# The attention part of a graph-attention and mixture-of-experts kernel rewritten: raw x with centred weights, roots by logarithm and exponential, seven stages, routing in batches

## What was changed

It rewrites part 1 and leaves the loop of part 2. The layer norm is no longer applied to x: x itself is transposed, the weights have their mean over the input dimension taken out (`gatw_c`, `wr_c`), and the row's root scales what comes out (Wh on ScalarE, ei, ej and the logits on VectorE). The roots, formerly powers on GpSimd, are exp(-0.5 ln) on ScalarE and one Newton step on VectorE. x1 is written straight into the payload, which has six slots in place of two. Token numbers come from one iota on GpSimd, which also computes the low parts of the weights in place of VectorE. Part 1 has seven stages; each stage of a step is one round after the one before. The choice of experts and the ranks are made for two steps at once, except for the first two and last two steps, and counts are kept as running bases. Tile 0 of part 2 waits for the stores by first expert alone; those of the last two steps by second expert are issued last.

```diff
+    BATCHES = ((0,), (1,), *((n, n + 1) for n in range(2, STEPS - 2, 2)), (STEPS - 2,), (STEPS - 1,))
...
+    BT = TS * max(map(len, BATCHES))
...
-    WSLOTS, RSLOTS, YSLOTS = 3, 12, 4
+    WSLOTS, RSLOTS, YSLOTS, PSLOTS, XLOADS = 3, 12, 4, 6, 4
...
+        STAGES = 7
         def walk_part1(run):
             for n in range(STEPS + STAGES - 1):
-                run(*(Step(n - k) if 0 <= n - k < STEPS else None for k in range(STAGES)))
-        def setup_of(z):
-            return range(2 * z.n - 2, 2 * z.n) if z and 1 <= z.n <= SPLIT_STEPS else ()
+                run(n, *(n - k if 0 <= n - k < STEPS else None for k in range(STAGES)))
...
+        def setup_of(n):
+            return range(2 * n, 2 * n + 2) if 0 <= n < SPLIT_STEPS else ()
...
-            for u in range(2):
-                sp.wait_ge(s[f"sent0_{u}"], 16 * TS * (STEPS // 2))
-                sp.wait_ge(s[f"sent1_{u}"], 16 * TS * (STEPS // 2))
+            for q in range(PSLOTS):
+                sp.wait_ge(s[f"sent0_{q}"], 16 * TS * len(range(q, STEPS, PSLOTS)))
...
+            built(pool.tensor_scalar(center[:, :], ident[:, :], -1.0 / P, None, ALU.add))
...
-            def root1(st):
-                pool.wait_ge(s["var1_made"], st.n + 1)
-                pool.tensor_tensor(rstd1[:, st.u], var1[:, st.u], nhalf[:, 0], ALU.pow).then_inc(s["rstd1_made"], 1)
-            def root2(st):
-                pool.wait_ge(s["var2_made"], st.n + 1)
-                pool.tensor_tensor(rstd2[:, st.u], var2[:, st.u], nhalf[:, :, :], ALU.pow)\
-                    .then_inc(s["rstd2_made"], 1)
-            def address(st):
-                if st.late(2):
-                    pool.wait_ge(s[f"sent1_{st.u}"], 16 * TS * st.i)
-                pool.tensor_copy(pay[:, st.u, :, TOKEN].bitcast(I32), dest[:, :]).then_inc(s["dest_made"], 1)
-                pool.wait_ge(s["dest_made"], st.n + 1)
-                pool.tensor_scalar(dest[:, :], dest[:, :], float(TS * P), None, ALU.add)\
-                    .then_inc(s["dest_next"], 1)
-                pool.wait_ge(s["dest_next"], st.n + 1)
...
+            def split_low(e):
+                u = e % WSLOTS
+                pool.wait_ge(s["w_high_made"], e + 1)
+                pool.wait_ge(s["bfold_read"], e - e % 2 + 2)
+                pool.tensor_scalar(raw[:, e % 2, 0:H], raw[:, e % 2, 0:H], pcol[:, e, G_COL:G_COL + 1], None, ALU.mult)\
+                    .then_inc(s["w_scaled"], 1)
+                pool.wait_ge(s["w_scaled"], e + 1)
+                pool.tensor_tensor(weight(u, 0, 1).bitcast(F32R), raw[:, e % 2, 0:H], weight(u, 0, 0), ALU.subtract)
+                pool.tensor_tensor(weight(u, 1, 1).bitcast(F32R), raw[:, e % 2, H:WCOLS], weight(u, 1, 0), ALU.subtract)\
+                    .then_inc(s["w_split"], 1)
...
+            def send(k, b):
+                dram, col, width = KINDS[k]
+                pos = (POS0, POS1)[k]
+                for p in BATCHES[b]:
+                    for t in range(TS):
+                        row = pay[:, p % PSLOTS, t]
                         pool.indirect_dma_start(
-                            out=dram[:, :],
-                            out_offset=bass.IndirectOffsetOnAxis(ap=pay[:, st.u, t, pos:pos + 1].bitcast(I32), axis=0),
-                            in_=pay[:, st.u, t, col:col + width], in_offset=None).then_inc(s[f"sent{k}_{st.u}"], 16)
-            def run(z, a, b, c, d, e):
-                if e:
-                    send(e, range(1, TS))
-                if z:
-                    root1(z)
-                if d:
-                    address(d)
-                if b:
-                    root2(b)
-                if d:
-                    pool.wait_ge(s["xn_made"], d.n + 1)
-                    pool.wait_ge(s["x1_copied"], d.n + 1)
-                    pool.wait_ge(s["pos_made"], d.n + 1)
-                    pool.wait_ge(s["weights_made"], d.n + 1)
-                    send(d, range(1))
+                            out=dram[:, :], out_offset=bass.IndirectOffsetOnAxis(ap=row[:, pos:pos + 1].bitcast(I32), axis=0),
+                            in_=row[:, col:col + width], in_offset=None).then_inc(s[f"sent{k}_{p % PSLOTS}"], 16)
+            def run(n, A, B, C, D, E_, F, G):
+                for e in setup_of(n - 1):
+                    split_low(e)
+                if E_ is not None:
+                    if E_ >= PSLOTS:
+                        name, value = sent(1, E_ - PSLOTS)
+                        pool.wait_ge(name, value)
+                    pool.iota(pay[:, E_ % PSLOTS, :, TOKEN].bitcast(I32), pattern=[[P, TS]], base=TS * P * E_,
+                              channel_multiplier=1).then_inc(s["token_made"], 1)
+                if ends_batch(G):
+                    b = batch_of[G]
+                    pool.wait_ge(s["pos_made"], b + 1)
+                    pool.wait_ge(s["weights_made"], b + 1)
+                    pool.wait_ge(s["xn_made"], G + 1)
+                    pool.wait_ge(s["token_made"], G + 1)
+                    if b == 0:
+                        pool.wait_ge(s["pay_cleared"], 1)
+                    send(0, b)
+                    if b < len(BATCHES) - 2:
+                        send(1, b)
             walk_part1(run)
+            for b in range(len(BATCHES) - 2, len(BATCHES)):
+                send(1, b)
...
+            def roots(n, B, E_):
+                if B is not None:
+                    act.wait_ge(s["var1_made"], B + 1)
+                if E_ is not None:
+                    act.wait_ge(s["var2_made"], E_ + 1)
+                act.activation(lnvar[:, n % 2], var[:, n % 2], ACT.Ln, scale=2.0 ** -LN_DOWN).then_inc(s["ln_made"], 1)
+                act.wait_ge(s["ln_made"], n)
+                act.activation(rough[:, n % 2], lnvar[:, n % 2], ACT.Exp, bias=ln_shift[:, :], scale=-0.5)\
+                   .then_inc(s["rough_made"], 1)
...
-            def normed(c, which, to):
-                for t in range(TS):
-                    last = act.activation(to[:, t], xall[:, TS * c.n + t], ACT.Identity,
-                                          bias=shift2[:, c.u, which, t:t + 1], scale=rstd2[:, c.u, which, t:t + 1])
-                return last
...
+            def run(n, A, B, C, D, E_, F, G):
+                if 1 <= n <= STEPS + 3:
+                    roots(n, B, E_)
+                if D is not None:
+                    copy_PT(D, 0)
+                    copy_PT(D, 1)
+                if E_ is not None:
+                    act.wait_ge(s["x1T_ready"], E_ + 1)
+                    if E_ >= 1:
+                        act.wait_ge(s["logits_ready"], E_)
+                    act.copy(x1T[:, :], ps_x1T[:, :]).then_inc(s["x1T_copied"], 1)
+                if A is not None:
+                    act.wait_ge(s["xT_ready"], A + 1)
+                    if A >= 2:
+                        act.wait_ge(s["wh_ready"], A - 1)
+                    act.copy(xT[:, A % 2], ps_xT[:, :]).then_inc(s["xT_copied"], 1)
+                if C is not None:
+                    act.wait_ge(s["bias_made"], C + 1)
+                    if C >= 2:
+                        act.wait_ge(s["pT1_ready"], C - 1)
+                        act.wait_ge(s["p_made"], GS * (C - 1))
+                    exps(C, range(TS // 2))
+                    exps(C, range(TS // 2, TS))
+                if B is not None:
+                    act.wait_ge(s["rstd_made"], n)
+                    act.wait_ge(s["wh_ready"], B + 1)
+                    if B >= 3:
+                        act.wait_ge(s["O_ready"], B - 2)
+                    for t in range(TS):
+                        last = act.activation(Wh[:, B % 3, t, 0:P], ps_Wh[:, t], ACT.Copy,
+                                              scale=rstd[:, n % 4, 0, t:t + 1])
+                    last.then_inc(s["wh_copied"], 1)
+                if ends_batch(F):
+                    b = batch_of[F]
+                    act.wait_ge(s["gap_made"], b + 1)
+                    L = TS * len(BATCHES[b])
+                    act.activation(ew[:, b % 2, 0:L], dlt[:, b % 2, 0:L], ACT.Exp).then_inc(s["ew_made"], 1)
+                if E_ is not None:
+                    act.wait_ge(s["shift_made"], E_ + 1)
+                    if E_ >= PSLOTS:
                         for k in range(TOPK):
-                            act.wait_ge(s[f"sent{k}_{c.u}"], 16 * TS * c.i)
-                    normed(c, 1, pay[:, c.u, :, XN:XN + D]).then_inc(s["xn_made"], 1)
-                    act.copy(pay[:, c.u, :, X1:X1 + D], xall[:, TS * c.n:TS * (c.n + 1), :]).then_inc(s["x1_copied"], 1)
+                            name, value = sent(k, E_ - PSLOTS)
+                            act.wait_ge(name, value)
+                    for t in range(TS):
+                        row = pay[:, E_ % PSLOTS, t]
+                        last = act.activation(row[:, XN:XN + P], row[:, X1:X1 + P], ACT.Identity,
+                                              bias=shift2[:, E_ % 2, t:t + 1], scale=rstd[:, n % 4, 2, t:t + 1])
+                    last.then_inc(s["xn_made"], 1)
```

(231 more changed lines are left out.)

606 lines of the change are left out of this document (207 added, 399 removed).

## What the kernel has to compute

```
x  (32, 256, 128) f32, adj (32, 256, 256) int32          # 8192 tokens of width 128
h    = layernorm(x);  Wh = h @ W.T;  ei = Wh @ a[:128];  ej = Wh @ a[128:]
e    = leaky_relu(ei[:, :, None] + ej[:, None, :], 0.2)
x    = x + softmax(where(adj == 0, -inf, e)) @ Wh        # rows without a neighbour give 0
xt   = layernorm(x)
top2 of softmax(xt @ Wr + br) over 8 experts, their two weights normalised to sum 1
xn   = (xt - mean) * rsqrt(var + 1e-5)
y_e  = gelu((xn * ln_g[e] + ln_b[e]) @ W1[e] + b1[e]) @ W2[e] + b2[e]      # H = 512
x    = x + w_1 * y_first + w_2 * y_second
```

## Baseline

| what | before |
| --- | --- |
| time, median of 3 (lowest to highest) | 572.05 us (569.46 to 574.25) |
| profiled execution: time, span | 571.83 us, 569.8 us |
| PE, PEld busy | 424.7 us (75%), 391.5 us (69%) |
| DVE busy | 400.5 us (70%) |
| ACT busy | 390.3 us (69%) |
| POOL busy | 355.6 us (62%) |
| chain that ended last | PE 44%, POOL 24%, issue 14%, DMA 8%, DVE 5%, ACT 4% |
| part 2 | 290 us to the end, 280 us |

### Its profile

The page is one execution under the profiler, slowest core; times in us unless marked ns, Lnnn a source line. Parts: engine busy times, 40 slices in busy tenths (PEclk is TensorE's granted clock), DMA queues, the critical chain, the costliest instruction groups (busy, mean ns, idle before and its releaser), DMA issues.

```text
span 569.8 us, 12426 instructions
## 1 busy us (share of the span) xinstructions
PE 424.7 (75%) x3159; PEld 391.5 (69%) x3159; DVE 400.5 (70%) x1687; ACT 390.3 (69%) x933; POOL 355.6 (62%) x371
## 2 busy tenths in 40 slices
PE   1677776666666666620069999899999989998993
PEld 1566655555555555620059999899999979998992
DVE  3598987888888887653027777677777767777773
ACT  1458867776666677631058878788888868887881
POOL 5022377888888888776505666566663656666765
PEclk9988877777777777765569999999999999999997
DMA  6598863333333511115864667847432473485361
GB/s 199 182 303 281 295 135 114 119 116 112 119 112 113 159 59 65 68 61 170 304 199 127 187 213 209 273 137 208 136 106 83 124 245 105 133 265 175 117 211 35
DMA packets 66567, 90.79 MB, mean 159 GB/s; under 512 B 11345, under 2 KB 48887, under 8 KB 66496
## 3 DMA queue, kind: packets, MB, share of 16 engines
q1 hardware_dynamic: 55296, 67.67, 39.4%
q0 software_dynamic: 10112, 21.27, 11.0%
q10 hardware_dynamic: 1088, 1.07, 0.6%
HBM read 119.64 MB, written 36.27 MB: 274 GB/s over the span
## 4 chain that ended last, share of the span: by engine, by line
PE 44%; POOL 24%; issue 14%; DMA 8%; DVE 5%; ACT 4%; SPq 1%; POOLq 0%; DVEq 0%; ACTq 0%
PE bank L840 17%; POOL rows_by_first L536 10%; POOL rows_by_second L536 9%; PE pair L818 9%; PE hid_a L818 8%; DMA rows_by_second<-pay 3%; PE bank L807 3%; PE bank L829 2%; DMA wexp<-split_weights 2%; DMA raw<-in_L_ffn_W_dram 2%; POOL rstd L515 2%; PE bank L767 1%; PE bank L743 1%; POOL out_dram L563 1%; ACT pay L599 1%
## 5 line engine op out<-in xcount | busy, mean ns | idle before, releaser
L840 PE MATMUL bank<-hid_split,wexp 128*128 128x256 f32 x936 | 129.7, 287 | 2.7 <-DMA wexp<-split_weights 1.3
L563 POOL DMA_INDIRECT part_by_second<-sc,xall x78 | 84.7, 1086 | 66.1 <-DVE sc L1138 54.2
L840 PEld LDWEIGHTS bank<-hid_split,wexp 128*128 128x128 f32 x936 | 115.6, 189 | 3.6 <-DMA wexp<-split_weights 1.9
L563 POOL DMA_INDIRECT out_dram<-sc,xall x78 | 83.4, 1070 | 50.1 <-DVE sc L1138 35.5
L1119 DVE TENSOR_TENSOR hid_split<-ex,hid_split 128x512 fp32r<-128x512 f32 x156 | 100.1, 683 | 4.9 <-ACT hid_split L688 4.9
L688 ACT CAST hid_split<-ex 128x512 fp32r<-128x512 f32 x156 | 90.0, 640 | 0.0
L1110 DVE TENSOR_SCALAR sc<-bank,wexp 128x256 f32<-128x256 f32 x78 | 37.7, 484 | 60.9 <-PE bank L840 60.9
L536 POOL DMA_INDIRECT rows_by_first<-pay x64 | 67.2, 1051 | 18.3 <-issue 16.6
L668 ACT ACTIVATE ex<-hid_a,wexp 128x256 f32<-128x256 f32 x156 | 61.2, 476 | 20.7 <-PE hid_a L818 20.3
L536 POOL DMA_INDIRECT rows_by_second<-pay x64 | 61.6, 962 | 21.2 <-issue 21.2
L668 ACT ACTIVATE ex<-pair,wexp 128x256 f32<-128x256 f32 x156 | 61.2, 475 | 16.5 <-PE pair L818 16.4
(11 more groups left out here) (152 smaller groups left out, 849.3 us busy)
## 6 DMA issues: line engine op xcount, KB each, us to landing
wexp<-split_weights SPq DMA_DIRECT2D x78, 514.0 KB
wexp<-split_weights SPq DMA_DIRECT2D x78, 512.5 KB
xall<-rows_by_first SPq DMA_DIRECT2D x39, 260.0 KB, 2.8
adj_sb<-in_adj_dram SPq DMA_DIRECT2D x16, 512.0 KB, 5.2
split_weights<-wexp SPq DMA_DIRECT2D x8, 1024.0 KB, 5.7
xall<-rows_by_second SPq DMA_DIRECT2D x39, 132.0 KB, 2.1
xall<-part_by_second SPq DMA_DIRECT2D x39, 128.0 KB, 2.1
xall<-in_x_dram SPq DMA_DIRECT2D x16, 256.0 KB, 3.8
```

The costliest lines, as they stand in the source:

```text
L563: pool.indirect_dma_start(out=dram[:, :], out_offset=bass.IndirectOffsetOnAxis(ap=in_row(n, c, pos, 1).bitcast(I32), axis=0), in_=yw[:, n ...
L840: last = pe.matmul(ps_yT[:, 0:SLOTS], weight(weight_slot(n), 1, wpart, c).bitcast(F32R), hid_split[:, n % 2, hpart, c].bitcast(F32R), star ...
```

## Forecast, written ahead of the run

The prediction took GpSimd to bound part 1, narrowly still after the change, at 10.2 us per step; tile 0 would begin near 252 to 256 us instead of 288, part 2 keep 280 us: 572 - 34 = 538 us, range 523 to 560.

## On the chip

The kernel now needs 4.6% more time.

The changed kernel takes 599.2 us (median; 598.8 to 600.5) where the kernel before, beside it on the same chip, takes 573.15 us: ratio 1.046, 95% interval 1.039 to 1.053. It is slower. An execution more than 1.5% above the fastest one of its kernel is left out of times and ratios; of all the kernels here this concerns the profiled execution of the last experiment alone.

What follows compares the result with a forecast made beforehand.

Steps and rivals of the forecast that it cites:

- a ring of 13.8 us per step: Part 1 before the change, from 98 us: GpSimd's eight indirect stores, 10.2 us, then powers, address arithmetic and restart, 3.6 us.
- the powers and address work: GpSimd work in part 1 that the change removes: powers 2.7 us each step, address work and gaps 0.9 us.
- The other engines' 9.2 us per step: Part 1 before the change: the engines besides GpSimd were put at 9.2 to 11.4 us busy per step.
- Fourteen steps of 10.2 us: Part 1 after the first double batch: GpSimd's back-to-back stores set 10.2 us per step, ending at 253 us.
- the first double batch: Part 1: the first batch of two steps was forecast at about 110 us, ahead of the fourteen steps.
- the sum: Whole kernel: 572 us less 34 us gives 538 us, with tile 0 beginning near 252 to 256 us instead of 288.
- First store at 75 to 85 us: Start of part 1: deeper pipeline and low parts on GpSimd during DMA-busy set-up delay the first store from 69 us.
- 8 us for landing, plan and weights: Between part 1's stores and tile 0: 8 us allowed, so that tile 0 begins near 252 to 256 us.
- an unchanged part 2: Part 2, the expert loop, was forecast to keep its 280 us.
- The strongest rival: Part 1: set-up and cross-engine waits give 14.5 us per step, tile 0 31 us later, 603 us; slower had chance 0.05.

Runs made afterwards that it cites:

- the last experiment: The changed kernel with weight reload ahead of the adjacency load, low parts on VectorE, ei and ej scaled ahead of the residual: 554.6 us, 0.961 to the kernel before.

## Review

### Why the prediction was wrong

Main cause of the outcome: part 1 starts its stores 50.6 us later (first store at 119.6 us instead of 69.0 us) and wins back only 21.2 us of that up to the load of the first tile at 315.0 us, and 1.7 us behind it. About half of the late start, 23.5 us, is shown to be the way in which the set-up of the experts' weights was put into the rounds. With the set-up block of SyncE's queue ahead of the loads and the weights' low parts on VectorE again, the first store started at 96.1 us and the kernel took 575.7 us, ratio 1.002 (0.999 to 1.005) to the kernel before, in place of 599.2 us and 1.046.

- **GpSimd bounds part 1 before the change, a ring of 13.8 us per step: right.** It was also right that the powers and address work would leave it. The stores kept their cost, 1015 and 983 ns in the mean against 1051 and 962 ns. The other engines' 9.2 us per step should read 9.4 us (92 of 135 us at 13.8 us a step), which changes nothing.
- **"Fourteen steps of 10.2 us": wrong, and it is a wrong mechanism.** The prediction took busy times near 10 us for all four engines and let the slowest of them set the round. It did not follow the program order across engines. The round is a ring through two engines: attention output on TensorE, residual and statistics on VectorE with the scaling of ei and ej (the two parts of the attention scores) queued behind them, 2.9 us from the residual's start to the logits, then logits and the spreading of ej on TensorE, which waits 2.6 us a round for it. It took 12.7 us per step, so that the rate won 1.1 us a step and not 3.6 us. With ei and ej scaled ahead of the residual, that one line moved, rounds took 10.9 us, VectorE was busy for 9.8 of them, and the kernel took 574.9 us, ratio 1.000 (0.998 to 1.003). From the first double batch to the last first-choice store the sum had 133 us, and the change took 153.1 us.
- **"First store at 75 to 85 us": mis-sized by 35 to 45 us, the largest error of the sum.** The first double batch, put at about 110 us, started at 157.5 us. The prediction counted two more stages and a busy DMA; DMA was in fact idle for half of the time from 20 to 65 us. Two waits were overlooked. SyncE asked for the raw weights of a round behind an adjacency load that waited for that round's mask (VectorE's conversion of the adjacency), so that 7.1 us of loading fell into each round in full: 24.0 us a round. And GpSimd's low parts, three instructions of 1.27 to 1.56 us for each of two experts, waited for the bias fold on TensorE and held the reload up next. With the reload alone moved ahead of the adjacency load the kernel took 586.8 us (1.020) and the first store came 12.8 us earlier; with the low parts alone back on VectorE 592.9 us (1.027) and 6.3 us; with both 575.7 us (1.002) and 23.5 us, over 4 us more than the two apart, so each wait hid a part of the other.
- **The rest of the late start**, 27.1 us between 69.0 and 96.1 us, is about the size of the two further rounds that the seven stages put ahead of the first store, at 12.7 us each. That this is its cause is an estimate from the traces and not shown; a pipeline of fewer stages was not tried.
- **"8 us for landing, plan and weights", and an unchanged part 2: near enough.** From the last first-choice store to tile 0's load the change takes 4.4 us, and part 2 differed by 1.7 us; both made the kernel faster than the sum had it.
- **The strongest rival was the outcome.** It laid 603 us to set-up and the waits between engines, at an even 14.5 us a round, with tile 0 starting 31 us later. The measured 599.2 us come from three rounds of 24.0 us in set-up and about 12.7 us each from then on, and tile 0's load starts 29.4 us later. The causes that it named are those found; that its even rate gives nearly the same time is luck. Its chance of 0.05 was far too low for a change that moves every stage of a kernel and whose waits had not been walked through.

That ranks are made for two steps at once, for which GpSimd waits, is not a cause: with batches of one step the kernel took 603.4 us, ratio 1.048 (1.043 to 1.053). With all three repairs together (the reload ahead of the adjacency load, the low parts on VectorE, ei and ej ahead of the residual) it took 554.6 us, ratio 0.961 (0.953 to 0.969). The idea of the change gains, its order of waits lost it; the 538 us of the prediction were not reached, and what part of the remaining 17 us is due to the two further rounds ahead of the first store stays open.

### What to carry to other kernels

When a pipeline is restaged, busy times per engine give only a floor: walk one round through every in-order queue, the DMA queue's too, and write down which instruction each wait stands behind. A load needed in round n must not stand in its queue behind something that waits for round n. Where one engine's short result is needed by another, issue it ahead of the long work that nobody waits for at once; here one moved line was worth 24 us.

### What the runs showed of the hardware

- **A short wait costs TensorE twice.** In the change TensorE stood still for about 2.6 us of every 12.7 us. In the window of one such wait (159.2 to 161.0 us) the granted clock was still 0.87 in the mean; in the 4.0 us of full work behind it, it was 0.50, that is 1.2 GHz. The same ej matmuls took 438 ns in the mean of ten rounds, and 311 ns in the kernel with ei and ej scaled first, where the wait was 0.4 us a round. The Trainium skill, TensorE: Matmul & The Clock Gate, Part 1 (the HAM clock gate), says that the array's clock is set by how busy TensorE has been recently; the trace agrees with that, and it shows the fall behind waits as short as 2.2 us.
- **VectorE's small instructions stretched beside GpSimd's.** An instruction on 128x12 numbers took 985 ns in the mean while GpSimd subtracted 128x512 tensors, and 165 ns without GpSimd beside it. The Trainium skill, SBUF — State Buffer, section "SBUF: two separate sides", calls the port pair that the two engines share an exclusive lock, held for a whole instruction, which VectorE needs for two SBUF inputs or for its two-port modes. The stretched ones start inside a GpSimd subtraction and end within 0.1 us of its end, as that rule would have it; the scores, with one input in PSUM, kept their 410 to 415 ns. The third Newton instruction, beside GpSimd's scaling, took only 396 ns, though it starts 0.3 us into an instruction of 1.56 us, and the next two with two SBUF inputs (vmax and emax) run inside the same one and keep their 0.17 and 0.16 us. The rule does not explain that.
